# Row weights finished two units later on VectorE, and ScalarE scales the attention probabilities in four more units

### What does this kernel compute?

```python
xn = _layernorm(x)                                  # x: (2, 512, 256) f32
x = x + attn(xn) + ffn(xn)
# in both attentions
scores = q @ k.T / sqrt(128); scores = where(causal, scores, -big)
probs = softmax(scores); z = probs @ v; out = z @ W_O
# router of ffn (T = 1024 tokens, E = 32, K = 4)
probs = softmax(xf @ gate_w.T)
_, sel = top_k(probs + bias_e, K)
rw = take_along_axis(probs, sel)
rw = rw / maximum(sum(rw, -1), 1e-12)               # the weights of the four choices
moe = sum over the chosen experts e of rw[e] * (silu(x @ weg[e]) * (x @ weu[e])) @ wed[e]
```

### What does the change do?

`ACT_NORMS` grows from steps 40 to 43 to steps 36 to 43. `route_m`, which ran in step 38 before the projections' results are taken, is dissolved: its reduction over `match` moves to the start of step 40 (`route_0`), and the sums, reciprocal, multiplication and the copy of slot numbers move to the end of step 40 (`route_1`), behind `z_part`. The semaphore `rows_done`, for which the first scatter waits, is raised there and no longer at the end of step 39.

```diff
-    ACT_NORMS = (HALF + 8, HALF + 9, HALF + 10, HALF + 11)
+    ACT_NORMS = tuple(range(HALF + 4, HALF + 12))
...
                     inner_lo(n)
-                    route_m(n)
                     for ch in chs[:2]:
                         chunk(ch, it)
                     z_part(n, it)
...
                     ve.tensor_scalar(et_t[:, 0:1], et_t[:, 0:1], float(E - 1), None, ALU.min).then_inc(et_done, 1)
-
-            def route_m(n):
-
-                if n == RANKS:
                     ve.wait_ge(weighed, 1)
-                    weights = x2r[:, :, D + 1 + TOPK:ROW]
-                    then(ve.tensor_reduce(weights, match, AX.X, ALU.add))
-                    then(ve.tensor_reduce(rsm[:, 3], weights, AX.X, ALU.add))
-                    then(ve.tensor_scalar(rsm[:, 0], rsm[:, 3], 1e-12, None, ALU.max))
-                    then(ve.reciprocal(rsm[:, 1], rsm[:, 0]))
-                    then(ve.tensor_tensor(weights, weights, rsm[:, 1].unsqueeze(2).to_broadcast([P, NT, TOPK]), ALU.mult))
-                    then(ve.tensor_copy(x2r[:, :, D], slot_t[:, 1:1 + NT]))
+                    then(ve.tensor_reduce(x2r[:, :, D + 1 + TOPK:ROW], match, AX.X, ALU.add))
...
                     ve.tensor_scalar(idx, top8[:, :, 0:TOPK], -1.0, None, ALU.add).then_inc(idx_done, 1)
-                    ve.tensor_copy(x2r[:, :, D + 1:D + 1 + TOPK], top8[:, :, 0:TOPK]).then_inc(rows_done, 1)
+                    then(ve.tensor_copy(x2r[:, :, D + 1:D + 1 + TOPK], top8[:, :, 0:TOPK]))
+                if n == RANKS + 2:
+                    weights = x2r[:, :, D + 1 + TOPK:ROW]
+                    then(ve.tensor_reduce(rsm[:, 3], weights, AX.X, ALU.add))
+                    then(ve.tensor_scalar(rsm[:, 0], rsm[:, 3], 1e-12, None, ALU.max))
+                    then(ve.reciprocal(rsm[:, 1], rsm[:, 0]))
+                    then(ve.tensor_copy(x2r[:, :, D], slot_t[:, 1:1 + NT]))
+                    ve.tensor_tensor(weights, weights, rsm[:, 1].unsqueeze(2).to_broadcast([P, NT, TOPK]),
+                                     ALU.mult).then_inc(rows_done, 1)
```

### What did one profiled run look like?

How to read it: one execution, slowest core, us unless ns; L and a number is a source line. 1 busy time by engine, 2 the same in 40 slices (tenths; PEclk the granted TensorE clock), 3 DMA queues, 4 the chain that set the end, 5 groups by cost and what they waited for, 6 DMA issues and landing times. The chain is left out here.

```text
span 761.0 us, 14679 instructions
## 1 busy us (share of the span) xinstructions
PE 738.3 (97%) x4710; PEld 661.2 (87%) x4710; DVE 575.2 (76%) x1736; ACT 510.9 (67%) x1270; POOL 481.0 (63%) x548
## 2 busy tenths in 40 slices
PE   7899999999999999999999999999999999999997
PEld 4778888888888898989788889999899999989996
DVE  6898979797888887676798666777677677767684
ACT  4787768787777875666436665666667666767762
POOL 5767678677867684327345764567565757656553
PEclk9999999999999999999999999999999999999999
DMA  6001000000101099501012453466967876767634
GB/s 197 14 9 36 15 22 15 21 23 15 43 28 30 15 311 263 127 15 43 15 29 49 132 174 99 112 161 147 241 151 179 197 169 145 149 157 164 134 64 135
DMA packets 102692, 76.99 MB, mean 101 GB/s; under 512 B 6918, under 2 KB 101466, under 8 KB 102618
## 3 DMA queue, kind: packets, MB, share of 16 engines
q1 hardware_dynamic: 91858, 63.41, 29.6%
q0 software_dynamic: 10608, 12.61, 10.6%
q10 hardware_dynamic: 152, 0.06, 0.0%
HBM read 51.36 MB, written 24.69 MB: 100 GB/s over the span
## 5 line engine op out<-in xcount | busy, mean ns | idle before, releaser
L714 POOL TENSOR_SCALAR probs<-probs,inv_sum 128x256 f32<-128x256 f32 (+1 forms) x239 | 141.3, 604 | 156.8 <-DVE inv_sum L1528 151.4
L1220 ACT ACTIVATE probs<-probs,neg_max 128x128 f32<-128x128 f32 (+3 forms) x256 | 143.1, 559 | 112.1 <-DVE neg_max L1522 111.0
L885 PE MATMUL s<-k_heads,q_heads 128*128 128x256 f32 (+2 forms) x576 | 138.0, 360 | 2.2 <-DVE neg_max L1522 1.9
L1522 DVE CUSTOM_DVE_ANT_0 probs<-s,mask 128x128 f32<-128x128 f32 (+3 forms) x256 | 120.0, 484 | 14.6 <-PE s L885 10.1
L776 POOL DMA_INDIRECT moe_sum_dram<-late,slot_tokens x63 | 103.0, 1635 | 26.8 <-ACT late L1308 13.4
L1537 DVE TENSOR_TENSOR probsT<-t,probsT 128x384 fp32r<-128x384 f32 (+2 forms) x192 | 101.1, 547 | 19.1 <-ACT probsT L1235 18.9
L1235 ACT ACTIVATE probsT<-t 128x384 fp32r<-128x384 f32 (+2 forms) x192 | 90.1, 487 | 16.2 <-PE t L1041 15.9
L885 PEld LDWEIGHTS s<-k_heads,q_heads 128*128 128x128 f32 x576 | 90.8, 189 | 8.3 <-DVE neg_max L1522 4.8
L1041 PE MATMUL t<-ident,probs 128*128 128x128 f32 x640 | 94.5, 274 | 2.7 <-POOL probs L714 1.8
L1041 PEld LDWEIGHTS t<-ident,probs 128*128 128x128 f32 x640 | 73.4, 140 | 9.0 <-POOL probs L714 3.6
L885 PE MATMUL zb<-probsT,v_heads 128*128 128x512 f32 (+2 forms) x351 | 69.0, 341 | 1.4 <-DVE probsT L1537 0.6
(11 more groups left out here) (277 smaller groups left out, 1655.2 us busy)
## 6 DMA issues: line engine op xcount, KB each, us to landing
x_slots_dram<-mask SPq DMA_DIRECT2D x1, 8480.0 KB, 41.2
late<-x_slots_dram SPq DMA_DIRECT2D x32, 265.0 KB, 4.5
late<-in_L_ffn_weg_dram SPq DMA_DIRECT2D x63, 128.0 KB
late<-in_L_ffn_weu_dram SPq DMA_DIRECT2D x63, 128.0 KB
late<-in_L_ffn_wed_dram SPq DMA_DIRECT2D x63, 128.0 KB
moe_sum_dram<-mask SPq DMA_DIRECT2D x2, 1152.0 KB, 6.8
raw_qk<-in_L_ffn_wq_dram SPq DMA_DIRECT2D x16, 128.0 KB, 2.3
raw_o<-in_L_ffn_wo_dram SPq DMA_DIRECT2D x8, 256.0 KB, 2.7
```

Source lines behind the costliest of these rows:

```text
L714: pool.tensor_scalar(piece, piece, rinv[:, u % 2, i:i + 1], 1.0, ALU.mult, ALU.mult).then_inc(p_norm, 1)
L885: m = pe.matmul(dst, lhs(a), rhs(b), start=first and i == 0, stop=last_ and i == 2, skip_group_check=skip)
L1220: act.activation(piece, piece, ACT.Exp, bias=nmax[:, u % 2, i:i + 1], scale=-1.0, accum_out=rsum[:, u % 2, i:i + 1]).then_inc(e_done, 1)
L1522: ve.tensor_tensor_reduce(pr[:, u % 2, P_OFF[i]:P_OFF[i] + width], bS[i % 2][:, 0:width], mask_t[:, S - width:S], INV_SCALE, BIG, ALU.add, ...
```

### How fast was the old version?

| | |
|---|---|
| median of 3 runs | 762.53 us (759.45 to 763.68) |
| profiled execution, its own time | 762.83 us |
| span in the profile | 761.0 us |
| busy share PE, DVE, ACT, POOL | 97%, 76%, 67%, 63% |
| multiplies by the inverse sum on POOL (L714) | 239 instructions, 141.3 us busy |
| scatters of token rows (L725) | 32 instructions, 31.3 us busy, 978 ns each |
| PE busy in 379 to 389, 389 to 400, 400 to 410, 410 to 421 us | 9.69, 9.26, 9.43, 10.55 us |
| DVE busy in the same stretches | 9.86, 9.67, 8.70, 8.21 us |
| ACT busy in the same stretches | 3.40, 5.07, 4.43, 9.10 us |

### Faster or slower?

Change in run time: +0.45%.

The changed kernel takes 763.52 us (median of 22 runs, 761.61 to 767.06), the kernel before 759.77 us (22 runs, 758.18 to 763.89). The ratio is 1.0045, 95% interval 1.0031 to 1.0059: slower by 0.45%, or 3.4 us. The 762.53 us of before that stood ahead of the prediction was the median of three runs and lay 2.8 us high. The profiled execution of the changed kernel took 764.65 us (span 762.9).

What follows compares the result with a forecast made beforehand. TensorE was taken to bound the kernel. The 1.3 us of steps 37 to 40 ran in parallel with 3.2 us of stall, about +3.2 at step 45, plus perhaps 1 to 2 for slot rows: 766.8 us, range 762.8 to 771.5.

Steps and rivals of the forecast that it cites:

- the late return of the slot rows: Step 45: slot rows come back some 11 us later, near when DVE needs them; may add 1 to 2 us.
- The term of the late scatters: First scatter 11.3 us later; after 4.1, 1.4 and 2.6 us absorbed, 3.2 us of stall before TensorE's transposes.
- Taking the weights out of step 38: Step 38: TensorE no longer waits 1.74 us for the k_heads behind the weights on DVE; about -1.7 us.
- ACT's multiplies in steps 37 and 39: Steps 37 and 39: TensorE waits for ACT's last multiply, ending about 1.2 us later than POOL's; 0.9 us each, +1.8.
- The reduction in step 40: Start of step 40: the moved reduction stands between mask and reciprocals, where TensorE already waits 0.29 us; +1.2 us.
- The sum of 1.3 us: Steps 37 to 40: -1.7 us for the weights, +1.8 for ACT's multiplies, +1.2 for the reduction; 1.3 us already collected.
- the bound of 0.5%: Whole kernel, chances given: 7% faster by over 0.5%, 35% within 0.5%, 58% slower by over 0.5%.
- nothing behind gives it back: Behind step 45: the loss is not recovered, as TensorE is 97% busy.

Runs made afterwards that it cites:

- the first four experiments: Against the kernel before: ACT's multiplies in steps 36 to 43 only, 1.0022; weights moved only, 1.0026; scatters late only, 1.0004; changed kernel with ACT also in step 44, 1.0002.

### Why the prediction had the cause right and the size too large

**The main cause.** The release of the first scatter moved from the end of step 39 to the end of step 40, POOL sent its 32 scatters back to back from 420.4 us (409.7 before) to 465 us, and the multiplies of step 44, which stand behind them in POOL's program, ended late: TensorE waited 1.90 us for them where it had not waited. With ACT doing those multiplies, and the scatters as late as ever, the kernel took 761.10 us and its ratio to before fell from 1.0045 to 1.0002, two intervals that don't meet. That pair of kernels gives this wait, with what it does to the clock, 3.3 us. A second pair gives 2.5 us: with POOL multiplying again in steps 36 to 39, the kernel took 762.13 us (ratio 1.0026) with step 44 on POOL and 760.19 us (0.9993) with step 44 on ACT. The Trainium skill, "TensorE: Matmul & The Clock Gate", section "Architectural detail", says where it lists the queue depths that GpSimd is strictly first in, first out, for each of its Q7 processors. The trace agrees: the last inverse sum was ready at 465.16 us, and the multiplies stood behind `w_kv` until 468.53 us.

```profile
465.00 0.16 DVE L1528 RECIPROCAL inv_sum<-row_sum 128x1 f32<-128x1 f32 x1 [0.47 <-ACT probs L1220]
```

**The step that failed.** The way by which the time is lost was forecast rightly; the terms of the sum were mis-sized. The term that failed outright is the late return of the slot rows, about 1 us of the 4.3 us forecast: it cost nothing. The term of the late scatters was 3.2 us and measured 2.6. The lower clock stood at nothing, and about 1 us of the loss is put down to it. And the kernel before, to which all this was added, was taken 2.8 us too slow.

**The arithmetic of the late scatters.** The prediction let the first scatter start 11.3 us later and took off what can absorb it: 4.1 and 1.4 us of POOL's idle time and 2.6 us between POOL's last multiply and TensorE's need. That left 3.2 us for TensorE at step 45, of which 1.3 were already collected in steps 37 to 40, so a wait of 1.9 us. The scatter started 10.7 us later (420.43 against 409.71): the `zT` operation ahead of the weights' last sums came 0.6 us late (417.77 against 417.17) and not 1.2. So 10.7 - 8.1 = 2.6 us are left for the whole stretch. The wait of 1.90 us matches the implied 1.9 partly by luck: the delay and TensorE's own shift were both taken too large, by 0.6 to 0.8 us, and their difference is what makes the wait. The 8.1 us to absorb were right within 0.2 us in three traces:

| | first scatter later | TensorE shifted in step 40 | difference | less 8.1 | wait seen |
|---|---|---|---|---|---|
| changed | 10.7 | +0.6 | 10.1 | 2.0 | 1.90 |
| weights' move alone, multiplies as before | 8.2 | -1.9 | 10.1 | 2.0 | 1.78 |
| only the scatters' release late, weights in step 38 | 7.5 | -1.7 | 9.2 | 1.1 | 1.00 |

All columns are in us against the trace of before. The shifts of -1.9 and -1.7 us hold 1.6 us that the trace of before lost to a stretch at the lower clock ahead of step 37 (last section); scatter and TensorE move by it alike, so the difference is free of it. By these three traces the wait is what the difference exceeds 8.1 us by, less 0.1 to 0.2 us. Releasing the scatters late without the weights' work makes the difference 0.9 us smaller, which halves the wait; that kernel took 761.10 us, 0.3 us more than before within an interval of -0.9 to +1.5 us.

**The slot rows.** The prediction let their late return add 1 to 2 us in step 45. This term was wrong, it was zero. In the timeline of the changed kernel SyncE reads the rows back at 466.65 us, and DVE's first operation on them follows its mask without a wait:

```profile
466.65 0.88 SPq L561 DMA_DIRECT2D late<-x_slots_dram  x2
...
474.18 0.08 DVE L1522 DVE_READ_ACCUMULATOR2_ANT neg_max<- 128x1 f32 x1
474.18 0.17 DVE L1845 TENSOR_TENSOR slot_match<-late,slot_numbers 128x16 f32<-128x16 f32 x1
```

7.5 us lie between, and the median transfer of this kind lands in 4.5 us. In this trace the wait of step 44 had put TensorE and DVE off as well. But the kernel with ACT in step 44 too has no such wait, reads the rows back as late, and its step 45 takes exactly as long as before:

```profile
466.63 0.88 SPq L561 DMA_DIRECT2D late<-x_slots_dram  x2
...
471.63 0.17 DVE L1845 TENSOR_TENSOR slot_match<-late,slot_numbers 128x16 f32<-128x16 f32 x1
```

**The terms of steps 37 to 40.** Taking the weights out of step 38 was to give back 1.7 us; it gave 1.9 us with the multiplies of steps 37 to 39 on POOL and 2.2 us with them on ACT. ACT's multiplies in steps 37 and 39 were to cost 0.9 us each; where the clock stayed full, they cost 0.70 in step 37 and 0.48 in step 39. Step 39 took 0.50 us longer without them too, by the weights' move; the forecast had no such term, and no run shows its cause. The reduction in step 40 was to cost 1.2 us and cost 1.0 to 1.1. The sum of 1.3 us was too high: at a full clock it was 0.5.

**The sum.** Without the clock, 0.5 us from steps 37 to 40 and 2.1 from step 44 make 2.6 us, against the 3.2 forecast for this point and 4.3 in all. The executions bear it out: among those with a mean granted clock of 0.999 or more, the changed kernel's median was 762.28 us (7 runs) and that of before 759.64 us (17 runs, those beside the first four experiments), 2.6 us apart; they were measured on different occasions, so this is support and no measurement by itself. What is left of the measured 3.4 us is 0.8 us. The prediction left out the lower clock, and over all runs the mean granted clock was 0.9968 in the changed kernel and 0.9985 in the one before; 0.0017 of 763 us is an estimate of 1.3 us for it. So the clock can account for the rest; its share, 0.8 to 1.3 us, is known no better than that, with an interval of 2.4 to 4.5 us around the 3.4.

**What came of it.** Slower was right, and 763.52 us lies in the range of 762.8 to 771.5, low in it. The forecast 766.8 us is 3.3 us too high. Of these, 2.8 us are the base, 762.53 us from three runs where 22 gave 759.77. The rest is the increase: 4.3 us were forecast, 3.4 measured by the ratio (3.75 by the two medians). The terms that made it too large are the slot rows (1 us counted, 0 found) and the scatters' delay (3.2 us for the whole stretch, 2.6 found); the clock (0 counted, about 1 found) works the other way and hid part of them, which is luck. With 0.45% the change lies just under the bound of 0.5%, and within it there was 35%, above it 58%.

### What carries over to other kernels?

An operation moved to relieve one engine also moves the release of everything that waits for it. Follow that release into the queue that it starts, add up the idle time there up to the next instruction that the bottleneck needs, and compare: here 8.1 us were free, the scatters came 10.1 us later as TensorE sees it, and TensorE waited out the difference, some 50 us later, for multiplies that stood behind them. If such a delay can't be avoided, take the urgent work out of that engine's program behind the burst: giving one more step's multiplies to ACT brought the ratio to before from 1.0045 to 1.0002. None of the kernels was measurably faster than the one before.

### What did the runs show of the hardware beyond that?

A wait of 1.9 us can cost more than 1.9 us, but not always. The same wait in step 37, in two kernels with the same program up to there, was followed by 3.4 us at 1.2 GHz in one trace (the changed kernel's, granted clock 0.62 from 378 to 382.5 us) and by none in the other, the changed kernel with ACT in step 44 too:

```profile
379.65 1.09 PE L1041 MATMUL t<-ident,probs 128*128 128x128 f32 x8 [1.87 <-ACT probs L1229]
...
381.17 1.53 PE L885 MATMUL j<-w_kv,xnT 128*128 128x512 f32 x6
```

The six matmuls on `w_kv` took 1.53 us here and 2.38 us there. The trace without the fall had had such a stretch already at 361 us. In this case one stretch of 3.4 us cost 1.6 us. The Trainium skill, "TensorE: Matmul & The Clock Gate", section "Part 1: The HAM clock gate", says of the clock's rise at the start of a series of matmuls that its place varies from run to run. Of its fall within a kernel the traces here show that it comes in one and not in another: behind the wait of 1.87 us in two of three traces, behind that of 1.90 us in the only one that has it, and behind waits of 1.78, 1.42 and 1.00 us in none.

The clock also fell without a wait. In the trace of before, the stretch from 361 to 365 us follows the 32-column matmuls of the router's logits, with TensorE counted as busy throughout:

```profile
357.03 3.65 PE L954 MATMUL j<-gate_cols,late 128*128 128x32 f32 x32
...
361.00:365.00 4.00, 4.00 (x12) 3.10 (x12) 1.45 (x4) 0.58 (x1) 2.14 (x6) 0.57 0.14 39
```

Of the seven traces three have such a stretch there, two of 3.4 us and one of 6.8 us (the weights' move with ACT in steps 40 to 44, granted clock 0.51 from 360 to 367 us); the other four, the changed kernel's among them, have none behind the same matmuls.

That stretch alone put the traces of before and of the changed kernel 1.6 us apart before the change acted at all. So two spans (761.0 and 762.9 us) are a poor measure of a change of this size: over steps 37 to 45 the changed kernel's trace took 5.8 us longer, and in the spans it is 1.9 us. Of the 3.9 us between, 1.6 are that stretch, and 2.5 lie behind step 45, where the trace of before took longer: 0.8 us in the step in which TensorE waited 1.48 us for the transfer of slot rows at 551.8 us, and 1.7 us in one step near 665 us, which took 1.7 us less in the changed kernel and in three of the experiments, that with ACT's multiplies alone among them. The other steps differ by 0.2 us the other way. That wait for slot rows varied from 0 to 1.7 us over the seven traces; no run tells whether the change has a part in it or whether it is chance. The prediction's "nothing behind gives it back" is therefore not shown by the traces. Only the medians of many runs measure what the change costs in the end.
